# A third buffer for gathered rows and later scatters in the edge phase of a graph network

## What was changed

The buffers of gathered rows become three, those of the masked sums four, with as many semaphores. GpSimd first gathers x of the sources for groups 0 to 2, may run one group further ahead of the readers, and scatters a group's sums six steps after its gathers instead of four. The second phase takes its four buffers of gathered sums and of results from the new ones.

```diff
-        xg = [sb(f"xg{q}", [P, G, ROW + F]) for q in range(2)]
+        xg = [sb(f"xg{q}", [P, G, ROW + F]) for q in range(3)]
...
-        sm = [sb(f"sm{q}", [P, G, F]) for q in range(2)]
+        sm = [sb(f"sm{q}", [P, G, F]) for q in range(4)]
...
-        pg = [xg[0][:, :, 0:F], xg[1][:, :, 0:F]] + [a[:, 0:G * F].rearrange("p (g f) -> p g f", g=G) for a in zd]
-        res = [a[:, :, :] for a in sm] + [a[:, P:P + G * F].rearrange("p (g f) -> p g f", g=G) for a in vd]
+        pg = [a[:, :, 0:F] for a in xg] + [zd[0][:, 0:G * F].rearrange("p (g f) -> p g f", g=G)]
+        res = [a[:, :, :] for a in sm]
...
-            for i in range(GROUPS + 4):
-                q = i % 2
+            for i in range(GROUPS + 6):
+                q = i % 3
                 if i < GROUPS:
-                    wait(pool, a_xt_ps, i - 1)
-                    wait(pool, a_edge, i - 1)
-                    for n in range(i, i + 2 if i == 0 else i if i == 1 else i + 1):
+                    wait(pool, a_xt_ps, i - 2)
+                    wait(pool, a_edge, i - 2)
+                    for n in range(i, i + 3 if i == 0 else i if i < 3 else i + 1):
                         for j, t in enumerate(tiles(n)):
-                            gather(xg[n % 2][:, j, ROW:ROW + F], x, src_at[:, t:t + 1], a_xg[n % 2])
+                            gather(xg[n % 3][:, j, ROW:ROW + F], x, src_at[:, t:t + 1], a_xg[n % 3])
                     if i == 0:
                         for k in range(RING):
                             pool.wait_ge(piece_out[k], 16 * len(range(k, ROUNDS, RING)))
                     for j, t in enumerate(tiles(i)):
                         gather(xg[q][:, j, 0:ROW], meta, edge_at[:, t:t + 1], a_xg[q])
-                if i == 2:
+                if i == 5:
                     pool.wait_ge(sums_zero, 16 * GROUPS)
                     pool.wait_ge(flags_set, 1)
-                if i >= 4:
-                    wait(pool, a_sum, i - 4 + 1)
-                    for j, t in enumerate(tiles(i - 4)):
-                        scatter(sums_all, sum_at[:, t:t + 1], sm[q][:, j, :], a_acc[q])
+                n = i - 6
+                if n >= 0:
+                    wait(pool, a_sum, n + 1)
+                    for j, t in enumerate(tiles(n)):
+                        scatter(sums_all, sum_at[:, t:t + 1], sm[n % 4][:, j, :], a_acc[n % 4])
...
-                    wait(dve, a_acc[q], (h - 1) * (16 * G))
-                    wait(dve, a_lin[q], (h - 1) * 16)
-                    TT(sm[q][:, :, :], p_s[:, G * F:2 * G * F].rearrange("p (g f) -> p g f", f=F),
+                    wait(dve, a_acc[(r + 2) % 4], (i - 2) // 4 * (16 * G))
+                    wait(dve, a_lin[(r + 2) % 4], (i - 2) // 4 * 16)
+                    TT(sm[(r + 2) % 4][:, :, :], p_s[:, G * F:2 * G * F].rearrange("p (g f) -> p g f", f=F),
                        bc(last[:, grp(i - 2)], F), ALU.mult).then_inc(a_sum, 1)
```

More of the change, by code:

```diff
@@ L265, in gnn @@
         od_set = sem("od_set"); od_out = sem("od_out")
-        a_edge = sem("a_edge"); a_xg = [sem("a_xg0"), sem("a_xg1")]
+        a_edge = sem("a_edge"); a_xg = [sem(f"a_xg{k}") for k in range(3)]
         a_xt_ps = sem("a_xt_ps"); a_xt = sem("a_xt"); a_wh_ps = sem("a_wh_ps"); a_wh = sem("a_wh")
@@ L271, in gnn @@
         a_run = sem("a_run"); a_sum_ps = sem("a_sum_ps"); a_sum = sem("a_sum")
-        a_acc = [sem("a_acc0"), sem("a_acc1")]; a_lin = [sem("a_lin0"), sem("a_lin1")]; a_chain = sem("a_chain")
+        a_acc = [sem(f"a_acc{k}") for k in range(4)]; a_lin = [sem(f"a_lin{k}") for k in range(4)]; a_chain = sem("a_chain")
         b_pl = [sem("b_pl0"), sem("b_pl1")]; b_pg = [sem(f"b_pg{k}") for k in range(4)]
@@ L412, in body_a @@
                     sp.dma_start(prop[bass.ds((i - 3) * (G * P), G * P), :].rearrange("(g p) f -> p g f", p=P),
-                                 sm[1 - q][:, :, :]).then_inc(a_lin[1 - q], 16)
+                                 sm[(r + 1) % 4][:, :, :]).then_inc(a_lin[(r + 1) % 4], 16)
                 if len(steps) > 1:
@@ L425, in _ @@
             straight(GROUPS, body_a, 4)
-            sp.wait_ge(a_lin[0], 16 * ((GROUPS + 1) // 2))
-            sp.wait_ge(a_lin[1], 16 * (GROUPS // 2))
+            for k in range(4):
+                sp.wait_ge(a_lin[k], 16 * len(range(k, GROUPS, 4)))
             sp.wait_ge(xdt_set, CHUNKS)
@@ L489, in _ @@
                         gather(xg[q][:, j, 0:ROW], meta, edge_at[:, t:t + 1], a_xg[q])
-                if i == 2:
+                if i == 5:
                     pool.wait_ge(sums_zero, 16 * GROUPS)
                     pool.wait_ge(flags_set, 1)
-                if i >= 4:
-                    wait(pool, a_sum, i - 4 + 1)
-                    for j, t in enumerate(tiles(i - 4)):
-                        scatter(sums_all, sum_at[:, t:t + 1], sm[q][:, j, :], a_acc[q])
+                n = i - 6
[3 more added lines that the diff above has]
+                        scatter(sums_all, sum_at[:, t:t + 1], sm[n % 4][:, j, :], a_acc[n % 4])
             pool.wait_ge(a_edge, GROUPS)
-            pool.wait_ge(a_acc[0], 16 * G * ((GROUPS + 1) // 2))
-            pool.wait_ge(a_acc[1], 16 * G * (GROUPS // 2))
+            for k in range(4):
+                pool.wait_ge(a_acc[k], 16 * G * len(range(k, GROUPS, 4)))
             pool.wait_ge(x1d_set, CHUNKS)
@@ L598, in body_a @@
                 if live(i):
-                    wait(pe, a_xg[q], (h + 1) * (32 * G))
+                    wait(pe, a_xg[i % 3], (i // 3 + 1) * (32 * G))
                     wait(pe, a_xt, i)
@@ L602, in body_a @@
                     for j in range(G):
-                        last_mm = tr(p_t[:, j * P:(j + 1) * P], xg[q][:, j, META:META + 2 * F], ident[:, :])
+                        last_mm = tr(p_t[:, j * P:(j + 1) * P], xg[i % 3][:, j, META:META + 2 * F], ident[:, :])
                     last_mm.then_inc(a_xt_ps, 1)
@@ L813, in body_a @@
                     nc.scalar.copy(xt[0][:, :], p_t[:, :]).then_inc(a_xt, 1)
-                    wait(act, a_xg[q], (h + 1) * (32 * G))
-                    nc.scalar.copy(edge[:, grp(i), :], xg[q][:, :, 0:EF + 1])
-                    nc.scalar.copy(dst_at[:, grp(i)], xg[q][:, :, EF + 1].bitcast(I32)).then_inc(a_edge, 1)
+                    wait(act, a_xg[i % 3], (i // 3 + 1) * (32 * G))
+                    nc.scalar.copy(edge[:, grp(i), :], xg[i % 3][:, :, 0:EF + 1])
+                    nc.scalar.copy(dst_at[:, grp(i)], xg[i % 3][:, :, EF + 1].bitcast(I32)).then_inc(a_edge, 1)
                 dense_sq(k, steps[0])
```

## The program it belongs to

```python
def layer0(h, row, col, adj_v, deg_v):           # prop: one masked cosine message per edge
    Wh = h @ W + b
    sc = softplus(deg_coeff[0] * deg_v + deg_coeff[1])
    sim = sum(Wh[row] * Wh[col]) / maximum(norm(Wh[row]) * norm(Wh[col]), EPS)
    base = adj_v * sc * (row != col)
    prop_pos = segment_sum((base * relu(sim))[:, None] * Wh[col], row)
    prop_neg = segment_sum((base * -relu(-sim))[:, None] * Wh[col], row)
    return scale * (coeff[0] * prop_pos + coeff[1] * prop_neg + coeff[2] * Wh)
def layer1(x, row, col, edge_feat):
    h = silu(concat([x[row], x[col], edge_feat]) @ We1.T + be1)
    agg = segment_sum(silu(h @ We2.T + be2), row)
    h2 = silu(concat([x, agg]) @ Wn1.T + bn1)
    return h2 @ Wn2.T + bn2
x = layernorm(x + layer0(x, src, dst, edge_weight, edge_weight_n2))
x = layernorm(x + layer1(x, src, dst, edge_attr_32, ...))
```

## Baseline

| | |
|---|---|
| time, median of 3 runs | 1544.2 us (1540.39 to 1544.88) |
| the profiled execution: its time, its span | 1542.6 us, 1540.5 us |
| busy: TensorE, VectorE, ScalarE, GpSimd | 1058.1, 1098.2, 719.2, 1147.0 us |
| indirect transfers in the first phase's loop | 196 gathers of x, 196 of edge rows, 196 scatters |
| last scatter of the first phase starts | 1025.02 us |
| first gather of the second phase starts | 1027.93 us |

### Its profile

One profiled execution on the slowest core, in us unless ns is written; L12 is line 12 of the kernel. 1 busy time (PEld: TensorE's weight loads), 2 busy tenths in 40 slices (PEclk: granted clock), 3 DMA queues, 4 the chain that ended last, 5 costly groups with the idle time before them and its releaser, 6 DMA issues. The chain is left out here.

```text
span 1540.5 us, 30184 instructions
## 1 busy us (share of the span) xinstructions
PE 1058.1 (69%) x6217; PEld 799.6 (52%) x6217; DVE 1098.2 (71%) x3621; ACT 719.2 (47%) x1524; POOL 1147.0 (74%) x1190
## 2 busy tenths in 40 slices
PE   0114666788878877777787788727877777777772
PEld 0103545667666666666676666524545444445541
DVE  7776666788787777868677777737777776666662
ACT  2003444566555555655555555414454544444441
POOL 7777777567777777777777777757777777777776
PEclk9999999999999999999999999858999998888886
DMA  7995454333333333333333333221111111111110
GB/s 166 368 343 157 139 157 146 95 97 104 99 101 99 95 95 94 104 90 100 93 97 99 91 97 93 75 50 42 40 39 37 38 40 34 38 38 35 38 27 20
DMA packets 130382, 146.67 MB, mean 95 GB/s; under 512 B 77396, under 2 KB 80097, under 8 KB 130118
## 3 DMA queue, kind: packets, MB, share of 16 engines
q1 hardware_dynamic: 78128, 77.98, 17.0%
q0 software_dynamic: 37632, 41.31, 12.3%
q10 hardware_dynamic: 14486, 25.90, 4.4%
HBM read 65.11 MB, written 80.48 MB: 95 GB/s over the span
## 5 line engine op out<-in xcount | busy, mean ns | idle before, releaser
L458 POOL DMA_INDIRECT prop_sums<-sm,sum_at x196 | 191.8, 979 | 71.1 <-issue 57.0
L454 POOL DMA_INDIRECT xg<-in_x_dram,src_at x196 | 187.7, 958 | 74.2 <-issue 57.3
L454 POOL DMA_INDIRECT y_all<-in_x_dram,dst_i x196 | 189.0, 965 | 59.6 <-issue 59.6
L454 POOL DMA_INDIRECT xg<-edge_rows,edge_at x196 | 185.0, 944 | 59.9 <-issue 59.3
L578 PE MATMUL p_t<-x1t,wt 128*128 128x512 f32 x196 | 110.0, 643 | 99.8 <-ACT x1t L771 99.8
L762 ACT ACTIVATE sqd<-p_e 128x512 f32<-128x512 f32 x98 | 58.5, 597 | 152.4 <-PE p_e L544 105.3
L669 PE MATMUL p_w<-xt,wt 128*128 128x512 f32 x98 | 64.8, 748 | 92.1 <-ACT xt L900 92.1
L462 POOL DMA_INDIRECT out_dram<-sm,out_at x100 | 100.5, 1005 | 30.4 <-issue 29.5
L454 POOL DMA_INDIRECT xg<-prop_sums,dst_at x100 | 96.9, 969 | 32.1 <-issue 31.8
L462 POOL DMA_INDIRECT out_dram<-vd,out_at x96 | 96.2, 1002 | 29.2 <-issue 28.9
L544 PEld LDWEIGHTS p_e<-z_w,xdt 128*128 128x128 f32 x784 | 114.6, 210 | 4.6
(11 more groups left out here) (240 smaller groups left out, 3092.3 us busy)
## 6 DMA issues: line engine op xcount, KB each, us to landing
prop_sums<-y_all SPq DMA_DIRECT2D x49, 512.0 KB, 6.0
xd<-in_x_dram SPq DMA_DIRECT2D x98, 256.0 KB
out_dram<-od ACTq DMA_DIRECT2D x98, 256.0 KB
edge_rows<-y_all SPq DMA_DIRECT2D x14, 686.0 KB, 4.5
prop_sorted<-sm SPq DMA_DIRECT2D x49, 128.0 KB, 2.0
xd<-prop_sorted SPq DMA_DIRECT2D x25, 128.0 KB, 2.2
y_all<-in_x_dram,dst_i POOLq DMA_INDIRECT x196, 4.4
xg<-in_x_dram,src_at POOLq DMA_INDIRECT x196
```

The costliest lines, as they stand in the source:

```text
L454: nc.gpsimd.indirect_dma_start(to, None, table, bass.IndirectOffsetOnAxis(ap=index, axis=0))\
L458: nc.gpsimd.indirect_dma_start(table, bass.IndirectOffsetOnAxis(ap=index, axis=0), of, None)\
```

## Timing with the edit

Faster: a run takes 1.2% less time than it did.

The changed kernel takes 1524.63 us (1523.02 to 1524.68, 3 runs) against 1544.2: a ratio of 0.9878, with a 95% interval of 0.9865 to 0.9892. That is 18.8 us by the ratio and 19.6 us between the medians. The profiled execution takes 1524.68 us, its span is 1522.6 us (1540.5 before).

A forecast was written before the change was run, and what follows sets the result against it. GpSimd's issuing of indirect transfers was taken to bound the first phase, so only its idle time could go: 10.0 + 9.0 + about 4 less some 4 = 19 us, 1544.2 - 19 = 1525 us, range 1514 to 1539.

The forecast's parts named there:

- The pace is GpSimd's: Middle of the first phase: GpSimd sets the pace, 159 indirect transfers in 200 us, 1.26 us each, hardly waiting; steady pace can't fall.
- The start: 10.0 us from the third buffer: First phase's start, GpSimd's 12.12 us idle after group 1's edge rows: eight gathers of group 2, 10.0 us, fit in.
- The end: 9.0 us: First phase's end: GpSimd's waits of 5.96 and 3.65 us for the last two masked sums vanish, 9.0 us beyond usual.
- New waits, 3 to 6 us: Steps 2 to 5, without scatters: GpSimd meets the consumers early again, 3 to 6 us of new waiting.
- small waits that vanish, about 4: Smaller GpSimd waits that the deeper buffers absorb: about 4 us gained.
- The readers have slack: Later in the first phase: consumers faster than GpSimd on average, as TensorE waits 42.6 us for gathered rows in 16 groups.
- The other side: Consumers' pace ends the first phase, group 0's rows 5.0 us later push everything back: about 1549 us; chance of slower 0.05.
- The second phase unchanged: Second phase starts when GpSimd's last scatter has landed, and moves with it unchanged.

## Review

### Why the prediction was right

**The time.** 1525 us was forecast, 1524.63 measured. The main cause of the gain: GpSimd, whose issues of indirect transfers set the pace of the first phase, loses 18.4 of its 25.9 us of waiting there (waits counted above the ordinary 0.30 us gap), and the phase ends 18.39 us sooner. Its number of transfers and its pace are unchanged: 158 in 200 us in the middle of the phase, 159 before. Neither half of the change does this alone: the third buffer of rows by itself took 1543.89 us and the later scatters by themselves 1539.82, against 1543.74 before.

**The pace is GpSimd's.** Right. In the middle of the phase it is busy 151.8 of 200 us, with a gap of 0.30 us behind each of 158 transfers, while the DMA engines are busy 36%. The Trainium skill (Perfetto Trace Analysis, section on what "DMA-bound" means) counts this as one kind of being DMA-bound: the issuing engine's track is solid with slices, which are descriptor generation and not data movement. The trace agrees, by the two shares just given: the gaps of 0.30 us are nearly all the idle time there is, and the DMA engines are far from full.

**The start: 10.0 us from the third buffer.** Here the prediction's accounting failed, though not its sum. It put this gain down to the third buffer, which lets eight gathers of 1.25 us go into the 12.12 us gap. They do go there, but the buffer alone gained nothing (1543.89 us against 1543.74): the first scatter, four steps behind its gathers, waits for the first masked sum, which the readers began at 321.16 us with the buffer and at 320.89 without, and the idle time turns up again there, as 13.82 us. Only when the scatters are moved back as well does GpSimd have something to issue in that time, the next groups' gathers. In the whole change the gap shrinks from 12.12 to 3.78 us, 8.3 us and not 10.0, because the readers started 1.6 us later in that execution; the profiles of the six kernels have the first transposes between 283.9 and 287.2 us, and gathering x of two groups first, as before, left them at 287.0.

**The end: 9.0 us.** Right in size: GpSimd waited 5.96 and 3.65 us there, and these waits are gone. Which sums they were for was misread. The forecast set six groups of scatters (30.5 us) against the 24 us from the last gather to the end of the second wait, and took that for the last sum. VectorE's last two sums, in the kernel before and in the changed one:

```profile
1014.98 0.39 DVE L1272 TENSOR_TENSOR sm<-p_s,last 128x256 f32<-128x256 f32 x1
1017.70 0.42 DVE L1272 TENSOR_TENSOR sm<-p_s,last 128x256 f32<-128x256 f32 x1 [2.33 <-PE p_s L642]
...
994.59 0.39 DVE L1273 TENSOR_TENSOR sm<-p_s,last 128x256 f32<-128x256 f32 x1
997.31 0.42 DVE L1273 TENSOR_TENSOR sm<-p_s,last 128x256 f32<-128x256 f32 x1 [2.33 <-PE p_s L643]
```

Eight scatters followed the second wait without another, so the two waits were for the last sum but two and the last but one; the last one was there at 1018.12 us, before its turn at 1021.21. In the changed kernel five groups of scatters, not six, stand between the last gather and those of the last sum but one: their turn comes at 997.72 us, 2.7 us after that sum is there, and the last group's at 1002.81, 5.1 us after its own. So the forecast came out with less to spare than it reckoned. With scatters five groups back two waits of 0.94 and 3.34 us above the gap remained and the kernel took 1530.75 us: five is not enough, six is. Nor do these 9.0 us stand as a gain by themselves: with the scatters moved back but only two row buffers, the waits at the end go too, and the kernel gained just 3.9 us (1539.82), because GpSimd, which then has no scatters before step 6, waits for a free row buffer instead, 10.03 us before step 2 and 6.00 us before step 6.

**New waits, 3 to 6 us; small waits that vanish, about 4.** Both too large. The new waits, before steps 7 and 8 of GpSimd's loop, are 0.86 and 1.07 us, 1.3 above the gap; the 3.00 us that looked like one was there before, a step earlier. Small waits for sums were 2.4 us in all (11.4 less the 9.0 of the end). So the sum was 8.3 - 1.3 + 9.0 + 2.4 = 18.4, and not 10.0 + 9.0 + 4 - 4 = 19: the errors nearly cancel, and that the forecast came within a microsecond is in part luck.

**The readers have slack.** Right, and it is where the shift becomes visible. With more in flight GpSimd runs ahead early: the last edge gather of group 6 is issued at 331.62 us instead of 351.96. ScalarE still reads that group at 363.88 us (362.28 before), and up to group 12 (450.31 us, 448.69 before) nothing is gained at the readers. Then they use the lead up: from group 6 to group 26 they take 13.9 us for a group, less than GpSimd's 15.2. ScalarE's read of group 26, before and after:

```profile
661.26 0.20 ACT L816 COPY dst_at<-xg 128x4 int32<-128x4 int32 x1
...
641.33 0.20 ACT L817 COPY dst_at<-xg 128x4 int32<-128x4 int32 x1
```

The rest of the phase runs some 20 us ahead. TensorE's waits for rows fall from 42.6 to 24.4 us, and that goes with GpSimd's lead and not with the third buffer as such: the buffer alone left them at 43.7.

**The other side**, that the readers' pace ends the phase and the later edge rows push everything back (1549 us), did not come. Group 0's rows came 5 us later, and moving them forward again, with x of two groups gathered first, changed nothing beyond the noise (1523.57 us).

**The second phase unchanged.** Right: 513.1 us from its first gather to the end, 512.6 before, though its buffers were put elsewhere.

### What to carry to other kernels

A wait of the engine that sets the pace is gained only if that engine then has work up to the next point where the same readers hold it back; otherwise the idle time moves there. So two small changes can be worth nothing and 3.9 us alone and some 19 together, and a test of one part alone would have thrown both away. For a queue of issues, write down for each step which event of the readers it needs, and add up the issues between two such events; for the end of a phase, count for each of the last results the issues between the last load and its own store, against the delay from that load to the result; here the last result but one was the tightest.

### What was not expected of the hardware

The start of the readers differs by up to 3.3 us between the profiles of the six kernels, one for each (first transposes at 283.9 to 287.2 us), and the difference stays as a shift for some 75 us. The changed kernel and the one with scatters five groups back have the same work up to there and still start at 287.2 and 284.9 us. Why is not known, so a change of a microsecond or two in one trace of this stretch is not to be read as an effect.

The three kinds of indirect transfer here cost GpSimd nearly the same: 0.94 us for 128 edge rows, 0.96 for 128 rows of x, 0.98 for a scatter of 128 sums. The Trainium skill (DMA: Bandwidth & Descriptors, section on the anatomy of one DMA on the gpsimd path) calls descriptor generation small and says that many can be emitted before their cost shows. The cost does show in the rows here: 588 indirect transfers of the first phase take 564.5 us of GpSimd's busy time (187.6 + 185.1 + 191.8), and they, with the gaps between them, are nearly all that the phase takes. How a transfer's time splits between a fixed part and its descriptors no run here shows.
